# The passage from attention to the FFN, put in another order of work

## The edit

Seven things are done.

1. The last macro is no longer run as a `macro`. Its scores are issued ahead of the whole output projection of chunk 14, and then come the transposes of the first FFN x, which go through the two projection banks.
2. The nine weight groups are turned one or two at a time between the remaining attention work, and not all of one weight in a row.
3. VectorE converts the gate and down weights, and ScalarE only the up weights. The squares get a place of their own and are taken between the copies.
4. The first FFN statistics run ahead of macro 60, and their power on GpSimd after macro 61.
5. The matmul of the check sum goes ahead of the last group of the last output projection.
6. The statistics of the FFN's second 512 tokens become VectorE's last work in the attention block.
7. The last y is copied out of its PSUM bank, normalised and added to x inside the FFN's block.

Some tensors move to other addresses for it. The diff, cut to its core:

```diff
         for part in ("hi", "lo"):
             w["o", part] = sb(f"wo_{part}", [P, PAIRS, E], F32R)
         ffn = ffn_start(nc, outer, weights_at)
+        ffn.update(moments)
         attn = ExitStack()
         with attn:
...
         masks, mean, rstd = keep["masks"], keep["mean"], keep["rstd"]
         bq, bk = keep["bias_col"][:, 0:PAIRS], keep["bias_col"][:, PAIRS:2 * PAIRS]
         xn, xnt = keep["xn"], {part: keep["xnt", part] for part in ("hi", "lo")}
+        ffn["squares"] = nc.alloc_sbuf_tensor_at("f_squares", [P, len(FFN_WEIGHTS), HIDDEN * E // P], F32, offset=keep["key_at"])
+        q_at = -(-nc.sbuf_base // 32) * 32
         q = hi_lo("q", [P, SLOTS, CHUNK])
+        for n, part in enumerate(("hi", "lo")):
+            ffn[f"xnt_{part}"] = nc.alloc_sbuf_tensor_at(f"f_xnt_{part}", [P, KE, FCHUNK], F32R,
...
+        s_at = -(-nc.sbuf_base // 32) * 32
         key, v = {part: keep["key", part] for part in ("hi", "lo")}, keep["v"]
         s = sb("s", [P, SLOTS, 4, WIN])
+        for name, shape in (("y", [P, 2, E]), ("stats", [P, 2, 6]), ("mv", [P, 2, 2]), ("var", [P, 2]), ("rstd", [P, 2]),
+                            ("neg", [P, 2])):
+            ffn[f"last_{name}"] = nc.alloc_sbuf_tensor_at(f"f_last_{name}", shape, F32, offset=s_at)
+            s_at += -(-4 * int(np.prod(shape[1:])) // 32) * 32
         pt = sb("pt", [P, 2, 2, 4 * P])
         ot = hi_lo("ot", [P, PAIRS, CHUNK])
...
+            def turn_weights(*groups):
+                for at in groups:
+                    i, g = divmod(at, GROUPS)
+                    pe.wait_ge(ffn[f"flt_done_{FFN_WEIGHTS[i]}"], 1)
                     if at >= len(turn_banks):
                         pe.wait_ge(ffn["wt_lo"], at - len(turn_banks) + 1)
+                    else:
+                        pe.wait_ge(ffn["xnt_lo_signal"], at + 1)
                     for f in range(GROUP):
                         last = nc.tensor.transpose(turn_banks[at % len(turn_banks)][:, f * P:(f + 1) * P],
                                                    ffn_source(ffn, FFN_WEIGHTS[i], g * GROUP + f), ident[:, :])
                     last.then_inc(ffn["wt_mm"], 1)
 
+            def transpose_first_x():
+                pe.wait_ge(lo_done, qk_count(2 * MACROS - 1))
+                pe.wait_ge(v_done, v_count(TILES, 1))
+                pe.wait_ge(ffn["xn_done"], 1)
+                for k in range(KE):
+                    for tile in range(TB):
+                        last = nc.tensor.transpose(turn_banks[k][:, tile * P:(tile + 1) * P], ffn["xn"][:, tile, k * P:(k + 1) * P],
+                                                   ident[:, :])
+                    last.then_inc(ffn["xt_mm"], 1)
+
...
-            for m_ in range(MACROS):
+            for m_ in range(MACROS - 1):
                 macro(m_)
 
+            for k in pairs_of(MACROS - 3):
+                transpose_weights(k)
+            for k in pairs_of(MACROS - 1):
+                scores(k)
+            output_projection(CHUNKS - 2)
+            transpose_first_x()
+            for k in pairs_of(MACROS - 3):
+                weights_times_values(k)
             for k in pairs_of(MACROS - 2):
                 transpose_weights(k)
+            turn_weights(0, 1)
             last_output_projection(0)
+            turn_weights(2, 3)
             for k in pairs_of(MACROS - 2):
                 weights_times_values(k)
+            turn_weights(4, 5)
             last_output_projection(1)
-            pe.wait_ge(lo_done, qk_count(2 * MACROS - 1))
-            pe.wait_ge(v_done, v_count(TILES, 1))
-            turn_weight(0)
-            turn_weight(1)
+            turn_weights(6, 7)
             for k in pairs_of(MACROS - 1):
                 transpose_weights(k)
+            turn_weights(8)
             last_output_projection(2)
-            turn_weight(2)
             for k in pairs_of(MACROS - 1):
                 weights_times_values(k)
             transpose_r(CHUNKS - 1)
-
-            pe.wait_ge(ffn["xn_done"], 1)
-            pe.wait_ge(pt_a, 2 * MACROS)
             pe.wait_ge(pt_b, 2 * MACROS)
-            for k in range(KE):
-                for tile in range(TB):
-                    last = nc.tensor.transpose(ps_st[0][k][:, tile * P:(tile + 1) * P], ffn["xn"][:, tile, k * P:(k + 1) * P],
-                                               ident[:, :])
-                last.then_inc(ffn["xt_mm"], 1)
-            last_output_projection(3)
-
             pe.wait_ge(ffn["sum_chain"], 1)
             nc.tensor.matmul(ps_st[1][1][0:1, 0:P], ffn["lo_sum"][:, 0:1], ident[:, :], start=True, stop=True).then_inc(ffn["sum_mm"], 1)
+            last_output_projection(3)
...
             def weight_squares(i):
 
-                act.wait_ge(ffn["wt_mm"], len(FFN_WEIGHTS) * GROUPS)
                 act.wait_ge(ffn["wt_lo"], (i + 1) * GROUPS)
-                if i:
-                    act.wait_ge(ffn["sums_done"], i)
-                nc.scalar.activation(ffn["squares"][:, :], ffn[f"wt_{FFN_WEIGHTS[i]}_lo"][:, :].bitcast(F32), ACT.Square,
+                nc.scalar.activation(ffn["squares"][:, i, :], ffn[f"wt_{FFN_WEIGHTS[i]}_lo"][:, :].bitcast(F32), ACT.Square,
                                      accum_out=ffn["lo_sums"][:, i:i + 1]).then_inc(ffn["sums_done"], 1)
 
-            last_a, last_b = pairs_of(MACROS - 1)
+            exponentials(old_a, range(4))
+            first_weights_out(older_a)
+            first_weights_out(older_b)
+            exponentials(old_b, range(4))
+            act.wait_ge(ffn["in_up"], 16)
+            nc.scalar.copy(ffn["flt_up"][:, :], ffn["int_up"][:, :]).then_inc(ffn["flt_done_up"], 1)
             exponentials(last_a, range(4))
-            output_hi(MACROS - 3)
-            for k in pairs_of(MACROS - 2):
-                first_weights_out(k)
-            exponentials(last_b, range(4))
-            for n in FFN_WEIGHTS[:2]:
-                act.wait_ge(ffn[f"in_{n}"], 16)
-                nc.scalar.copy(ffn[f"flt_{n}"][:, :], ffn[f"int_{n}"][:, :]).then_inc(ffn[f"flt_done_{n}"], 1)
-            output_hi(MACROS - 2)
-            weight_hi(0)
-            weight_hi(1)
-            for k in pairs_of(MACROS - 1):
-                first_weights_out(k)
-            weight_hi(2)
-            output_hi(MACROS - 1)
-            rt_out(CHUNKS - 1, last_rt)
+            output_hi(MACROS - 4)
+            y_out(CHUNKS - 2)
             for k in range(KE):
                 act.wait_ge(ffn["xt_mm"], k + 1)
                 if k == 0:
-                    act.wait_ge(misc_mm, misc_count("wo", CHUNKS - 1))
-                nc.scalar.copy(ffn["xnt_hi"][:, k, :], ps_st[0][k][:, :]).then_inc(ffn["xnt_hi_signal"], 1)
-            for i in range(len(FFN_WEIGHTS)):
-                weight_squares(i)
-            y_out(CHUNKS - 1)
+                    act.wait_ge(scores_mm, 2 * MACROS)
+                nc.scalar.copy(ffn["xnt_hi"][:, k, :], turn_banks[k][:, :]).then_inc(ffn["xnt_hi_signal"], 1)
+            exponentials(last_b, range(4))
+            output_hi(MACROS - 3)
+            first_weights_out(old_a)
+            first_weights_out(old_b)
+            weight_hi(0, 1, 2, 3)
+            output_hi(MACROS - 2)
+            weight_hi(4, 5)
+            weight_squares(0)
+            weight_hi(6, 7)
+            for k in pairs_of(MACROS - 1):
+                first_weights_out(k)
+            weight_hi(8)
+            weight_squares(1)
+            weight_squares(2)
+            output_hi(MACROS - 1)
+            rt_out(CHUNKS - 1, last_rt)
 
...
+            def convert(n):
+                dve.wait_ge(ffn[f"in_{n}"], 16)
+                nc.vector.tensor_copy(ffn[f"flt_{n}"][:, :], ffn[f"int_{n}"][:, :]).then_inc(ffn[f"flt_done_{n}"], 1)
...
-            for m_ in range(MACROS):
+            for m_ in range(MACROS - 1):
+                if m_ == MACROS - 4:
+                    dve.wait_ge(x1_done, 2 * FCHUNK // CHUNK)
+                    first_statistics(0)
                 macro(m_)
 
-            for k in pairs_of(MACROS - 1):
-                mask(k)
-            for k in pairs_of(MACROS - 2):
-                second_weights_out(k)
-            output_lo(MACROS - 3)
-            for k in pairs_of(MACROS - 1):
-                normalisers(k)
-            y_normalise(CHUNKS - 2)
-            dve.wait_ge(ffn["in_down"], 16)
-            nc.vector.tensor_copy(ffn["flt_down"][:, :], ffn["int_down"][:, :]).then_inc(ffn["flt_done_down"], 1)
-            output_lo(MACROS - 2)
-            dve.wait_ge(x1_done, 2 * FCHUNK // CHUNK)
-            first_statistics(0)
-            weight_lo(0)
-            weight_lo(1)
-            for k in pairs_of(MACROS - 1):
-                second_weights_out(k)
+            older_a, older_b = pairs_of(MACROS - 3)
+            old_a, old_b = pairs_of(MACROS - 2)
+            last_a, last_b = pairs_of(MACROS - 1)
+            mask(old_a)
+            mask(old_b)
+            second_weights_out(older_a)
+            values_out(*value_piece(MACROS - 2))
```

(111 more changed lines are left out.)

## The program it belongs to

```python
half = WINDOW // 2                                   # WINDOW = 129
band = (jnp.abs(diff) <= half * DIL) & (diff % DIL == 0)
columns = jnp.where(band[None, None], scores, jnp.float32(0.0))
attn = jax.nn.softmax(columns, axis=-1)              # outside the band: exp(0 - max)
out = attn @ V
...
return out @ Wo + bo
...
gate = jnp.einsum('bsd,hd->bsh', x, wg)              # weights int32 / 127, HIDDEN = 768
up = jnp.einsum('bsd,hd->bsh', x, wu)
h = jax.nn.silu(gate) * up
return jnp.einsum('bsh,dh->bsd', h, wd)
...
x = x + _layernorm(_L0_attn_ref(_layernorm(x, axis=-1), ...), axis=-1)
x = x + _layernorm(_L0_ffn_ref(_layernorm(x, axis=-1), ...), axis=-1)
```

## Baseline

| | before |
|---|---|
| median of three runs | 976.97 us (974.22 to 978.94) |
| the profiled execution | 973.99 us, span 972.2 us |
| PE busy | 921.5 us (95%) |
| DVE busy | 764.4 us (79%) |
| ACT busy | 598.3 us (62%) |
| POOL busy | 418.0 us (43%) |
| mean granted TensorE clock | 0.987 |

### Profiler output for the unedited kernel

One profiled execution on the slowest core, in us unless ns is written; L12 is line 12 of the kernel. 1 busy time (PEld: TensorE's weight loads), 2 busy tenths in 40 slices (PEclk: granted clock), 3 DMA queues, 4 the chain that ended last, 5 costly groups with the idle time before them and its releaser, 6 DMA issues. The chain is left out here.

```text
span 972.2 us, 23744 instructions
## 1 busy us (share of the span) xinstructions
PE 921.5 (95%) x8031; PEld 808.5 (83%) x8031; DVE 764.4 (79%) x2898; ACT 598.3 (62%) x1846; POOL 418.0 (43%) x788
## 2 busy tenths in 40 slices
PE   5899999999999999999999999999999974999995
PEld 3578898989889898989898989898888863898885
DVE  5767878787887978787878787878878774888875
ACT  4255756665756666666767666657566664656553
POOL 3413435344435354444445353444353531335344
PEclk9999999999999999999999999999999997999998
DMA  9100000000000000000000000000000200000001
GB/s 324 42 2 5 2 1 2 2 2 1 2 2 1 2 2 1 2 2 2 1 2 2 1 2 2 2 2 2 2 1 1 99 2 0 23 22 32 32 22 44
DMA packets 12771, 16.90 MB, mean 17 GB/s; under 512 B 556, under 2 KB 11461, under 8 KB 12664
## 3 DMA queue, kind: packets, MB, share of 16 engines
q1 hardware_dynamic: 11960, 13.35, 4.1%
q10 hardware_dynamic: 704, 2.17, 0.6%
HBM read 11.22 MB, written 4.19 MB: 16 GB/s over the span
## 5 line engine op out<-in xcount | busy, mean ns | idle before, releaser
L1284 POOL TENSOR_SCALAR s<-s,neg_em,inv 128x256 f32<-128x256 f32 x512 | 278.0, 557 | 0.1
L895 ACT ACTIVATE s<-s,neg_m 128x256 f32<-128x256 f32 x512 | 254.3, 501 | 0.0
L1085 DVE CUSTOM_DVE_ANT_0 s<-ps_st,masks 128x256 f32<-128x256 f32 x512 | 186.2, 419 | 0.6 <-issue 0.6
L1281 POOL TENSOR_TENSOR r<-em,inv 128x12 f32<-128x12 f32 x128 | 27.3, 213 | 357.9 <-DVE inv L1117 357.9
L645 PE MATMUL ps_st<-ident,s 128*128 128x128 f32 x1024 | 135.2, 275 | 2.6 <-DVE m L1085 1.6
L893 ACT ACTIVATE em<-neg_m 128x4 f32<-128x4 f32 x128 | 26.6, 208 | 176.5 <-DVE neg_m L1090 176.5
L681 PE MATMUL ps_row<-pt,v 128*64 128x128 f32 (+1 forms) x1536 | 125.3, 312 | 0.1
L645 PEld LDWEIGHTS ps_st<-ident,s 128*128 128x128 f32 x1024 | 113.6, 141 | 12.1 <-issue 6.4
L1097 DVE COPY pt<-ps_st 128x512 f32<-128x512 f32 x128 | 87.5, 684 | 38.5 <-PE ps_st L645 36.9
L681 PEld LDWEIGHTS ps_row<-pt,v 128*64 128x64 f32 x1536 | 91.6, 137 | 27.0 <-issue 0.4
L895 ACT ACTIVATION_READ_ACCUMULATOR s<-s,neg_m 128x1 f32 x512 | 98.2, 192 | 0.0
(11 more groups left out here) (236 smaller groups left out, 2377.2 us busy)
## 6 DMA issues: line engine op xcount, KB each, us to landing
x_res<-in_x SPq DMA_DIRECT2D x8, 512.0 KB, 10.3
out<-f_y SPq DMA_DIRECT2D x16, 256.0 KB, 2.1
raw_k<-in_wk ACTq DMA_DIRECT2D x1, 1024.0 KB, 7.7
raw_v<-in_wv SPq DMA_DIRECT2D x1, 1024.0 KB, 10.5
raw_q<-in_wq ACTq DMA_DIRECT2D x1, 1024.0 KB, 11.4
raw_o<-in_wo SPq DMA_DIRECT2D x1, 1024.0 KB, 10.3
f_int_gate<-in_w_gate SPq DMA_DIRECT2D x1, 768.0 KB, 4.8
f_int_up<-in_w_up SPq DMA_DIRECT2D x1, 768.0 KB, 8.1
```

What stands on the lines that cost most here:

```text
L895: last = nc.scalar.activation(s[:, slot, u, :], s[:, slot, u, :], ACT.Exp, bias=neg_m[:, slot, u:u + 1], accum_out=total[:, slot, u:u + 1])
L1085: nc.vector.tensor_tensor_reduce(out=s[:, slot, u, :], in0=ps_st[k % 2][h][:, tile * WIN:(tile + 1) * WIN], in1=masks[:, at:at + WIN], sca ...
L1284: last = nc.gpsimd.tensor_scalar(s[:, slot, u, :], s[:, slot, u, :], neg_em[:, slot, u:u + 1], inv[:, slot, u:u + 1], ALU.add, ALU.mult)
```

## Timing with the edit

Run time went down by 1.4%.

| | before | after |
|---|---|---|
| median, runs of the comparison | 976.91 us (974.22 to 978.94) | 963.76 us (962.36 to 964.50) |
| the profiled execution | 973.99 us, span 972.2 us | 963.33 us, span 961.5 us |
| PE busy | 921.5 us (95%) | 922.0 us (96%) |
| mean granted TensorE clock | 0.987 | 0.992 |

The ratio of the times is 0.986, with a 95% interval of 0.9847 to 0.9874. The kernel is about 13 us faster. The two profiled spans differ by 10.7 us. The profiled execution of before took 973.99 us, less than any of the four runs behind the median, so the spans show less than the medians do.

The account below looks back on a forecast made before the run. The prediction took TensorE to bound the kernel nearly everywhere except in the passage to the FFN. It summed 976.97 - 8 - 3 + 1 to about 967, and said 967.5 us allowing for queueing, range 962.5 to 974.

Parts of the forecast that it names:

- the two savings it named: Handover from attention to the FFN, 8 us saved; the stretch from 785 to 804.88 us ahead of it, 3 us credited.
- The term for the handover: Last projection's last group to the FFN's first matmul: 7 us instead of 14.90, so 8 us saved.
- The term for the middle: From 785 to 804.88 us TensorE idles 5.7 us; spread weight groups and earlier last scores fill this, credited 3 us.
- The cause named for the 3.8 us wait: Between 785 and 804.88 us: TensorE waits 3.8 us for the gate's low part while VectorE stands behind the residual.
- The charge for the first FFN statistics: Statistics ahead of macro 60 put about 2 us on VectorE where TensorE is full; 1 us charged.
- The first pass's clock: FFN's first pass: may gain a little from a higher clock; counted as nothing.
- The forecast way to a slower kernel: Interleaved queues make TensorE wait for low parts and last softmax weights: ten us, 979 us; slower by over 0.5%: 0.04.

## Review

### Why the prediction was right, and where it missed

The prediction said 967.5 us with a range of 962.5 to 974; measured were 963.76 us, against 976.91 before (ratio 0.986, interval 0.9847 to 0.9874). The direction came out, and so did the two savings it named. Both were sized too small, one loss was not foreseen, and one row was misread. That the time lies well inside the range is in part luck: the savings were 1.5 and 2.7 us larger than said, and the unforeseen loss of 2.3 us took part of that back.

**The main cause of the gain is the handover from attention to the FFN.** From the last group of the last output projection to the FFN's first matmul it took 14.90 us before and takes 5.37 now, 9.5 us less. Before, one chain stood there, each piece waiting for the one ahead: two x copies, three squares, the check sum, and the copy, statistics, power, normalisation and addition of the last y. Three of its rows, the first square, the copy of y and its addition to x:

```profile
807.81 1.50 ACT L998 ACTIVATE f_squares<-f_wt_gate_lo 128x1536 f32<-128x1536 f32 x1
...
812.68 0.56 ACT L923 COPY y<-ps_row 128x512 f32<-128x512 f32 x1
...
816.87 1.26 POOL L1295 TENSOR_TENSOR x_res<-x_res,y 128x512 f32<-128x512 f32 x1 [0.85 <-DVE y L1151]
```

With the squares, the sum and y put back into that chain of the changed kernel, the handover took 13.46 us and the kernel 972.12 us, 8.4 us over the changed one. With y alone put back, it took 8.38 us and the kernel 968.26 us.

**The term for the handover was mis-sized.** The stretch was put at 7 us after the change, a saving of 8, and measured 5.37, a saving of 9.5. The 3.2 us of statistics and power were right (802.25 to 805.42 us). The rest was taken as 3.8 us and is 2.2: 0.5 us ahead of the statistics, since the sum's chain runs beside the last projection, and 1.7 us for the step into the next block.

**The term for the middle was mis-sized.** The middle holds the last attention work and the turning of the weights. The prediction credited 3 us of the 5.7 us that TensorE idled from 785 us to the last group. From the copy of chunk 14's softmax factors to the last group the stage shrank by 5.68 us, from 41.43 to 35.75 us. Of this, 4.2 us are idle time of TensorE (6.98 us before, 2.77 after) and 1.5 us are busy time for nearly the same matmuls (34.45 us before, 32.98 after), as the mean granted clock of the stage rose from 0.96 to 1.00. The prediction saw the fallen clock, but its 3 us name no amount for it. It also feared that ScalarE's and VectorE's strict queues would give half of the saving back. They did not: TensorE was busy for 9.97 of the ten microseconds from 785 us on, at full clock. Early scores and spread weight groups are both needed for it. With the scores put behind the projection the stage took 40.59 us and the kernel 969.92 us. With the weight groups in rows it took 42.05 us and the kernel 968.85 us. The one gives back 4.84 of the 5.68 us and the other 6.30, so the two are not to be added. The early x transposes and the moved statistics were not undone by themselves.

**The cause named for the 3.8 us wait was misread.** The prediction says that VectorE stands behind the residual while TensorE waits for the gate's low part. The residual ran on GpSimd from 789.05 us. VectorE's queue held the statistics of the FFN's first x ahead of the low part:

```profile
788.64 1.39 DVE L1365 BATCH_NORM_STATS2 f_x_stats<-x_res 128x6 f32<-128x256 f32 x4
...
790.63 1.28 DVE L1219 TENSOR_TENSOR f_wt_gate_lo<-ps_proj,f_wt_gate_hi 128x512 fp32r<-128x512 f32 x2
```

These are the statistics that the change moves ahead of macro 60, so the charge for them below bought part of the middle's saving. The waits for weight groups were 5.5 us before, and 3.0 us with the groups in rows again but the statistics early. How much of the difference is theirs was not tested.

**The charge for the first FFN statistics, placed ahead of macro 60, was right.** It was put at 1 us. The chunk that holds them takes 46.38 us instead of 45.52, and 46.38 to 46.46 us in four kernels that each undo another part of the change. It takes 45.67 and 45.66 us in the two that alter only addresses of the kernel before.

**The layout was missing from the sum.** The change moves small tensors ahead of the attention's weights, by which the FFN's weights slide 192 bytes, and lays the FFN's x elsewhere. A full pass of the FFN then takes 17.82 us instead of 17.54. The kernel before with nothing but this layout showed the same 17.82 us, and with x alone moved 17.53. Over eight passes that is 2.3 us given back, and the whole FFN of these two kernels took 154.5 and 152.2 us.

**The first pass's clock** was counted as nothing, and gave little. The first pass is 2.06 us longer than a later pass of its kernel before (19.59 against 17.53) and 1.66 us after (19.48 against 17.82), so 0.4 us came from it. The clock in the handover itself rose from 0.67 to 1.00. By the Trainium skill, "TensorE: Matmul & The Clock Gate", section "What's actually happening", a gate passes half or all of the clock by how busy TensorE has recently been. The traces agree in that: the mean granted clock from the last group to the first matmul was 0.67 over 14.90 us with 2.47 us busy, and 1.00 over 5.37 us with 1.90 us busy. Yet after the short gap the clock still dropped once the FFN ran (0.91 over its first pass). Before, it stood at half from 810.0 to 823.6 us, and after from 808.6 to 812.0. Most of what went fell where TensorE idled: inside the first pass it was 3.85 us before and is 3.41 now.

**The forecast way to a slower kernel did not come.** It was that interleaved queues make TensorE wait by turns for ten microseconds. In the changed kernel TensorE's listed waits between 755 us and the end of the attention's block add up to 3.9 us.

The stages of the two profiled executions sum to -10.7 us: -9.53 and -5.68, against +1.96 in the FFN, +0.86 and +1.69. The last is the stretch up to the softmax factors of chunk 13, whose work was not changed. Of its 1.69 us, 1.20 had come by the copy of chunk 2's factors, at 212.93 us before and 214.13 after; in the six other kernels measured this mark lay anywhere between 213.09 and 216.81 us. The traces show what this goes with. TensorE's granted clock from 36 to 52 us, before and then after, is the last but two of the numbers:

```profile
36.00:52.00 16.00, 11.99 (x68) 8.61 (x67) 6.49 (x20) 3.33 (x9) 2.44 (x8) 0.89 0.00 0
36.00:52.00 16.00, 11.97 (x61) 8.50 (x60) 6.64 (x20) 2.40 (x6) 2.57 (x9) 0.79 0.00 0
```

The mean clock of the first 60 us was 0.97 in the three of the eight profiles where the mark came by 213.43 us, 0.94 in the four from 214.13 to 215.34, and 0.91 in the one at 216.81. The kernel with the weight groups in rows has the changed kernel's start and showed 0.97, so the change alone does not make it. What sets it was not tried. The two spans, with 0.97 before and 0.94 after, so understate the gain by about these 1.2 us. Where the rest of the difference between the medians' 13.1 us and the spans' 10.7 us lies is open.

### What to carry to other kernels

At a boundary where all engines must meet, list what stands in a row behind the last large matmul. Each small step there costs its whole length, and work on results that the next block needs late can go into that block, under its matmuls. When drained work and preparation share in-order queues, start the longest chain first and put the preparation between pieces of it, one or two buffers at a time; undoing either lost most or all of what that stage had gained here. Compare a loop that was not touched before and after, since a moved address can give back part of the gain. And before two profiles are subtracted, compare their granted clock at the start, which here differed between kernels whose code is the same up to there.

### What the runs showed of the hardware that was not expected

**Matmuls of 512 columns depend on where their operands lie.** A run of four gate or up matmuls took 0.91 us (about 227 ns each) and took 0.93 (234 ns by the pass: 0.28 us over 48 matmuls is 6 ns each) once the weights and their neighbours lay 192 bytes on, with x at its new address. With x there alone it kept its 0.91. The matmuls of 256 columns in the same loop kept their 5.75 us per 48. The stationary weights start at 32 bytes past a multiple of 128 before, and at 96 past one after; x starts at 32 past one in both. Whether the stationary weights, their place relative to x or another of the shifted tensors does it was not told apart, and the 192 bytes without the new place of x were not run. By the Trainium skill, "SBUF — State Buffer", section "SBUF: two separate sides", TensorE has its own port and never waits for another engine; by that rule the address itself is left. The traces agree in so far as the pass was 17.82 us with and without the rest of the change; no run here set the other engines' traffic apart.

**A medium gap can cost the matmuls behind it more clock than a long one.** With the handover at 8.38 us the first pass took 20.54 us, 2.7 over a later one. At 13.46 us it took 19.80, 2.0 over. At 5.37 us it was 1.7 over. At 14.90 us, before, it was 2.1 over. The cost does not grow with the gap in these four traces, one execution each. It follows how long the clock stood at half inside the pass: 6.06 us (811.04 to 817.10 us, granted clock 0.50) after the gap of 8.38 us, 4.15 after 13.46, 3.85 after 14.90 and 3.41 after 5.37. The pass is longer by about half of that each time. Why the clock came back when it did was not tried.
